# Asking for the fourth expert pair's weights after the first gathered rows have landed

### What does this kernel compute?

```python
logits = x @ router_w.T                       # x: 3584 tokens x 512
wts, idx = top_k(softmax(logits), 8)
wts = wts / sum(wts)
...
xg = zeros((64, 64, 512)).at[e_s, pos_c].add(where(valid, x[tok_s], 0))   # 64 tokens for each expert
h = silu(einsum('ecd,efd->ecf', xg, w1)) * einsum('ecd,efd->ecf', xg, v1) # f = 192
y = einsum('ecf,efd->ecd', h, w2)
return zeros((T, D)).at[tok_s].add(y[e_s, pos_c] * w_s)
```

### What does the change do?

At the end of attention SyncE asks for the weights of pairs 1 and 2. It then waits until the first gather has landed (`xg_in[0]`), and asks for those of pair 3. Nothing else differs; `load_experts(p, k)` issues the two transfers of pair `p` into buffers `k`, `EARLY` is 1 and `RING` is 4.

```diff
             for u in range(2):
                 sp.wait_ge(rows_out[u], 16 * (TB + 1))
 
-            for k in range(EARLY, RING):
+            for k in range(EARLY, RING - 1):
                 load_experts(k, k)
+            sp.wait_ge(xg_in[0], 16)
+            load_experts(RING - 1, RING - 1)
             with sp.Fori(0, NIT - 1) as it:
                 for k in range(RING):
                     bank = DOWN + k % 2
```

### Where does the old version spend its time?

The page is one execution under the profiler, slowest core; times in us unless marked ns, Lnnn a source line. Parts: engine busy times, 40 slices in busy tenths (PEclk is TensorE's granted clock), DMA queues, the critical chain, the costliest instruction groups (busy, mean ns, idle before and its releaser), DMA issues.

```text
span 1738.8 us, 24327 instructions
## 1 busy us (share of the span) xinstructions
PE 1541.5 (89%) x8493; PEld 1214.6 (70%) x8493; DVE 928.5 (53%) x2187; ACT 760.6 (44%) x1887; POOL 678.8 (39%) x568
## 2 busy tenths in 40 slices
PE   6899999899999999999999999999999767767776
PEld 4677777788888788888878888788888533323332
DVE  3566664666665656566566656656665522322222
ACT  2333333665555555555555655555565111111111
POOL 1000000655555545555554555555554012312222
PEclk9999999999999999999999999999999868888888
DMA  7544453221211211211111121111110269999894
GB/s 246 183 169 150 165 196 142 85 81 49 79 51 50 67 46 45 68 60 52 52 64 45 46 73 56 51 53 63 46 47 20 96 206 298 287 269 296 290 288 105
DMA packets 64679, 205.74 MB, mean 118 GB/s; under 512 B 6763, under 2 KB 28549, under 8 KB 57413
## 3 DMA queue, kind: packets, MB, share of 16 engines
q1 hardware_dynamic: 54686, 184.92, 32.1%
q0 software_dynamic: 7264, 18.09, 4.5%
q10 hardware_dynamic: 2630, 1.43, 0.3%
HBM read 150.52 MB, written 53.90 MB: 118 GB/s over the span
## 4 chain that ended last, share of the span: by engine, by line
PE 62%; DMA 18%; DVE 10%; ACT 6%; issue 3%; POOL 1%; POOLq 0%; SPq 0%; ACTq 0%; DVEq 0%
PE bank L1277 51%; DMA out_rows<-ysum,si 15%; PE bank L1223 4%; ACT prob L771 4%; DVE probTl L906 3%; DVE negmax L896 3%; DVE ctxTl L911 2%; DMA f_q<-in_wquery 2%; PE bank L1138 2%; ACT ctxTh L782 2%; PE bank L1269 1%; DMA xg<-n_rows,gi 1%; PE bank L1376 1%; PE bank L1202 1%; PE bank L1193 1%
## 5 line engine op out<-in xcount | busy, mean ns | idle before, releaser
L771 ACT ACTIVATE prob<-bank,negmax 128x375 f32<-128x375 f32 x448 | 256.1, 574 | 441.1 <-DVE negmax L896 437.0
L692 POOL TENSOR_TENSOR prob<-prob,rinv 128x1500 f32<-128x1500 f32 x112 | 301.1, 2688 | 252.2 <-DVE rinv L901 252.0
L896 DVE TENSOR_REDUCE negmax<-bank 128x1 f32<-128x375 f32 x448 | 232.2, 541 | 282.8 <-PE bank L1277 282.8
L699 POOL TENSOR_TENSOR qpTl<-qpf,qpTh 128x512 fp32r<-128x512 f32 (+1 forms) x128 | 146.0, 1146 | 230.2 <-ACT qpTh L800 230.2
L906 DVE TENSOR_TENSOR probTl<-bank,probTh 125x512 fp32r<-125x512 f32 x336 | 210.0, 680 | 0.7 <-ACT probTh L778 0.7
L1277 PE MATMUL bank<-kvTh,qpTh 128*128 128x376 f32 x448 | 164.5, 367 | 32.0 <-ACT prob L771 20.8
L1277 PE MATMUL bank<-w_oh,ctxTh 128*128 128x512 f32 x448 | 184.9, 413 | 1.7 <-DVE ctxTl L911 1.4
L1277 PE MATMUL bank<-w_ol,ctxTh 128*128 128x512 f32 x448 | 178.4, 398 | 0.0
L1277 PE MATMUL bank<-w_oh,ctxTl 128*128 128x512 f32 x448 | 176.7, 395 | 0.0
L778 ACT CAST probTh<-bank 125x512 fp32r<-125x512 f32 x336 | 176.4, 609 | 0.5 <-PE bank L1223 0.5
L1223 PEld LDWEIGHTS bank<-ident,prob 128*125 128x125 f32 x1344 | 164.0, 187 | 9.5
(11 more groups left out here) (150 smaller groups left out, 2882.0 us busy)
## 6 DMA issues: line engine op xcount, KB each, us to landing
w13s<-in_w SPq DMA_DIRECT2D x32, 1536.0 KB, 8.5
qp_rows<-qst SPq DMA_DIRECT2D x32, 896.0 KB, 4.2
qpf<-qp_rows SPq DMA_DIRECT2D x32, 896.0 KB, 5.7
w2s<-in_w SPq DMA_DIRECT2D x32, 768.0 KB, 10.7
f_q<-in_wquery SPq DMA_DIRECT2D x16, 544.0 KB, 4.2
n_rows<-n2w SPq DMA_DIRECT2D x28, 288.0 KB, 2.1
xs<-in_x SPq DMA_DIRECT2D x32, 224.0 KB, 4.3
x<-in_x SPq DMA_DIRECT2D x28, 256.0 KB, 2.6
```

What stands on the lines that cost most here:

```text
L692: nc.gpsimd.tensor_tensor(prob[n % 2][:, :, :], prob[n % 2][:, :, :], rinv[:, n % 2, :].rearrange("s (h l) -> s h l", l=1).broadcast_to([P ...
L699: last = nc.gpsimd.tensor_tensor(by_block(qpTl[n % 2][:, c]), blocks(qpf[b % 2], q, w), by_block(qpTh[n % 2][:, c].bitcast(F32)), ALU.subt ...
L771: nc.scalar.activation(prob[n % 2][:, j, :], banks[bank][:, 0:L], ACT.Exp, bias=negmax[:, n % 2, j:j + 1], accum_out=rsum[:, n % 2, j:j + ...
L896: nc.vector.tensor_reduce(negmax[:, n % 2, j:j + 1], banks[bank][:, 0:L], AX.X, ALU.max, negate=True).then_inc(max_done, 1)
```

### What were the times without the change?

| | us |
|---|---|
| median of 3 runs | 1731.61 (1727.46 to 1732.23) |
| the profiled execution's own time | 1740.58 |
| its span in the trace | 1738.8 |
| last normed rows written (start + 2.06) | 1380.41 |
| placement done (`idx`) | 1397.33 |
| first pair's transposes start | 1410.47 |
| first add to the output issued | 1427.26 |

### What happened to the run time?

Run time stayed within half a per cent, down by 0.38%.

Over 22 runs of each kernel, the changed one takes 1724.37 us and the kernel before 1731.65 us (medians). The ratio is 0.9962, 95% interval 0.9947 to 0.9977, which is 6.6 us less (4 to 9; the two medians differ by 7.3). The profiled execution of the changed kernel took 1731.26 us, its span is 1729.5 us.

A forecast was written before the change was run, and what follows sets the result against it. The prediction took the kernel to be held by the first gather's wait behind weights in the DMA queues; a 7 us earlier first pair gave 1731.6 - 7 = 1724.6 us, between 1721 and 1730.5.

The forecast's parts named there:

- The first gather waits behind weights, and two pairs of weights are through the queue when it is issued.: Between attention and expert stage: gather shares DMA engines with three pairs' weights; about 4.8 MB moved by 1398 us, two pairs 4.7.
- The gather takes 4.5 us, the start moves by 7.: Start of expert stage: first gather lands after 4.5 us instead of 11.7, so the first pair starts about 7 us earlier.
- The fourth pair's weights have landed 8 us after the ask, and TensorE needs them some ten microseconds later.: First pairs: 2.36 MB asked for at about 1403 us take 8 us, landing near 1412, ten microseconds before TensorE needs them.
- The fear that these weights and gathers two to four delay each other until the lead is lost: First pairs: delayed weights collide with gathers two to four; 7 us lead and about 6 more lost, 1738 us; slower at 0.06.
- An earlier start comes out as an earlier end.: Whole expert stage: from 1470 us on it keeps its pace, so the 7 us earlier start should reach the end.
- the moved weights fill empty time, as at 1414 to 1418 us: Early expert stage: no bytes are added; the change fills time in which the DMA engines sat empty before.

### Why was the prediction right?

The prediction was 1724.6 us, 7.0 us less; measured were 1724.37 us and 6.6 us less by the ratio, 7.3 by the medians. The main cause of the outcome: with the fourth pair's weights out of the way, the first gathered rows land 3.80 us after their issue instead of 11.71, and the first pair starts 7.9 us earlier. The weights that were moved behind the gather travel when the DMA engines stood empty before (from 34 to 38 us after the last normed rows were sent off, 199 GB/s instead of none), so that 80 us after that point the engines have moved 2.3 MB more.

- *The first gather waits behind weights, and two pairs of weights are through the queue when it is issued.* Right, but for a small rest. In the changed kernel's trace the gather was issued at 1400.98 us; the third pair's last weights landed at 1403.5 and the gather at 1404.78, and from 1400.78 to 1404.78 us the DMA engines were at a share of 0.33. Asked for only 1.1 us ahead of the gather, the fourth pair's weights made it take 10.67 us again and the kernel 1731.62 us, against 1733.87 us for the kernel before on that chip (ratio 0.9989, 0.9964 to 1.0014). The Trainium skill ("DMA: Bandwidth & Descriptors", section "Issuing engines are not separate DMA queues") says that transfers started by different engines run on the same 16 DMA engines and interleave; the traces agree: GpSimd's first gather took 11.71 and 10.67 us with SyncE's weights beside it and 3.55 to 3.80 us without, and in the kernel before it landed at 1410.33 us, ahead of the last of the weights asked for 13 us before it (1413.1 us).
- *The gather takes 4.5 us, the start moves by 7.* A little small: 3.80 us and 7.9 us. The first add's lead is 8.9 us; most of the rest is that the first pair's first sixteen weight products took 4.60 us instead of 5.39. The granted clock rose in the last of them: it was 0.50, which is 1.2 GHz, until 1410 us, and 1.00, which is 2.4 GHz, from 1411. In the kernel before it was 0.50 until 1418 us, after those products had ended. In both the engine had idled and worked at 0.50 before that. The sum did not have this term.
- *The fourth pair's weights have landed 8 us after the ask, and TensorE needs them some ten microseconds later.* The size was off: the two transfers landed after 9.6 and 13.1 us, at 1414.4 and 1418.3 us, with gathers two to four under way beside them. TensorE came to them at 1425.7 us, so the slack covered it. The fear that these weights and gathers two to four delay each other until the lead is lost, for 1738 us, came true in small only: TensorE waited for neither in the first four pairs.
- *An earlier start comes out as an earlier end.* True for this change, not as a rule. With the third pair's weights held back as well the first pair started just as early, 22.1 us after the last normed rows were sent, and the kernel took 1733.86 us against 1733.87 (ratio 1.0013, 0.9988 to 1.0037): the DMA engines stood empty for some 8 us during the placement, the first add then took 15.72 us beside the late weights, and the fifth pair's rows 17.2 us (9.8 with the change). The fifth pair started 57.6 us after that point, as late as in the kernel before (57.7; 50.5 with the change). The prediction had the condition in its remark that the moved weights fill empty time, as at 1414 to 1418 us, but its sum was one of waits alone, and the same sum would have promised 7 us for that kernel too. That it came out here is in this part luck.

With the gather held back by 8 us and all else as in the change, the kernel took 1737.18 us, against 1733.87 for the kernel before (ratio 1.0023, 0.9997 to 1.0050): the early landing is needed. The kernel with the third pair's weights held back as well shows that it is not enough; two pairs' weights have to travel ahead of the gather. How a later transfer turns into a later end was not settled: from 2 to 80 us after the last normed rows, the DMA engines of that kernel were busy for more of the time than in the kernel before (0.87 against 0.80) and moved less (240 against 248 GB/s). What remains of the difference between 8.9 us of lead at the first add and 6.6 us at the end lies inside the interval of 4 to 9 us and was not traced. The two profiled executions ended 11.7 us apart, counted from the last normed rows, so a single execution does not give the gain to a few microseconds.

### What carries over to other kernels?

Where the first use of a stage waits for a small transfer, ask for just as many bytes ahead of it as the queue can move until it is issued (here 4.7 MB in 16 us), and for the rest when it has landed. Here fewer was as bad as more: with half of these bytes ahead of the gather the wait was as short, and the gain was gone (1733.86 us against 1733.87). So look at the transfers behind the wait too, here the first add and the fifth gather, and not only at the wait that the change shortens.

### What was not expected of the hardware?

At a DMA share of about 1 the rate was far from constant. With the third pair's weights held back as well it was 266 GB/s at a share of 1.05, for the 16.5 us in which weights, gathers and an add travelled together. In the changed kernel, with weights alone under way, it was 291 and then 374 GB/s:

```profile
1390.00:1394.00 4.00, 3.66 (x71) 3.27 (x69) 3.65 (x6) 0.00 (x0) 0.00 (x0) 0.50 1.04 291
1394.00:1398.00 4.00, 4.00 (x86) 3.70 (x86) 2.31 (x4) 0.00 (x0) 0.00 (x0) 0.50 0.99 374
```

A full share does not say how many bytes move; what sets the rate was not tested.
